# Integral image on TensorE: the next strip is turned in four quarters between the groups of prefix products

### What is the reference?

```python
integ = jnp.cumsum(jnp.cumsum(x, axis=-1), axis=-2)
...
# --- layer 2 (conv_preact) ---
x = x + _L2_conv_ref(_gn(x), L2_conv_w1_off, L2_conv_b1_off, L2_conv_w2_off, L2_conv_b2_off, L2_conv_w1_mod, L2_conv_b1_mod, L2_conv_w2_mod, L2_conv_b2_mod)
```

### Which lines change?

In a step, TensorE now runs the first group of products of the present strip, turns the first half of the next strip (two quarters in a row), runs the second group, turns the third quarter, runs the third group, turns the fourth quarter, and runs the fourth group. VectorE subtracts the first half behind the sums of the second group, and the second half behind the sums of the third group. The amount of work and its shapes stay as they are, and ScalarE's program is not touched.

```diff
--- before.py
+++ after.py
@@ -1281,14 +1281,15 @@
                 start(pe, p_ready, 4)
                 pe.wait_ge(mats_ready, 7 * (b + 1))
 
-                def tokens(n, par, load):
-
-                    pe.wait_ge(loaded[par], load * 16)
-                    for h in range(2):
-
+                def tokens(n, par, load, h, r0):
+
+                    if h == r0 == 0:
+                        pe.wait_ge(loaded[par], load * 16)
+                    if r0 == 0:
                         pe.wait_ge(t_lower, n * 2 + h)
-                        for r in range(SROWS):
-                            mm = pe.matmul(p_t[h][:, r * C:(r + 1) * C], x[par][:, r, 1 + 128 * h:129 + 128 * h], norm[:, 1:CP], start=True, stop=True)
+                    for r in range(r0, r0 + SROWS // 2):
+                        mm = pe.matmul(p_t[h][:, r * C:(r + 1) * C], x[par][:, r, 1 + 128 * h:129 + 128 * h], norm[:, 1:CP], start=True, stop=True)
+                    if r0:
                         mm.then_inc(t_ready, 1)
 
                 def begin(n0, load):
@@ -1296,11 +1297,11 @@
                     pe.wait_ge(fold_ready, (b + 1) * 2)
                     pe.matmul(p_n[:, 0:CP], fold[:], env.c("ident")[0:CP, 0:CP], start=True, stop=True).then_inc(turned, 1)
                     pe.wait_ge(norm_ready, b + 1)
-                    tokens(n0, 0, load)
+                    for h in range(2):
+                        for r0 in (0, SROWS // 2):
+                            tokens(n0, 0, load, h, r0)
 
                 def step(n, par, load, first, more):
-                    if more:
-                        tokens(n + 1, 1 - par, load if par == 0 else load + 1)
                     pe.wait_ge(t_lower, n * 2 + 2)
                     for i in range(4):
                         a, h = divmod(i, 2)
@@ -1318,6 +1319,9 @@
                             for k, (m, t) in enumerate(products):
                                 mm = pe.matmul(o, m, t, start=(k == 0), stop=(k == len(products) - 1))
                         mm.then_inc(p_ready, 1)
+                        for th, r0 in ((0, 0), (0, SROWS // 2)) if i == 0 else ((1, 0),) if i == 1 else ((1, SROWS // 2),) if i == 2 else ():
+                            if more:
+                                tokens(n + 1, 1 - par, load if par == 0 else load + 1, th, r0)
                 pipeline(pe, begin, step)
 
             @block.scalar
@@ -1346,23 +1350,20 @@
                     dve.memset(t[:], 0.0).then_inc(mats_ready, 1)
                 dve.wait_ge(mats_ready, 7 * (b + 1))
 
-                def halves(n, par):
-                    for h in range(2):
-                        dve.wait_ge(t_copied, n * 2 + h + 1)
-                        dve.wait_ge(p_ready, (n - 1) * 4)
-                        lower(dve, tok[par][1][:, h, :], p_t[h][:, 0:SROWS * C], tok[par][0][:, h, :], t_lower)
+                def half(n, par, h):
+                    dve.wait_ge(t_copied, n * 2 + h + 1)
+                    dve.wait_ge(p_ready, (n - 1) * 4)
+                    lower(dve, tok[par][1][:, h, :], p_t[h][:, 0:SROWS * C], tok[par][0][:, h, :], t_lower)
 
                 def begin(n0, load):
                     dve.wait_ge(p_ready, n0 * 4)
                     make_fold(dve, env, "c", b, fold[:], 128, fold_ready, b * 2)
                     dve.wait_ge(turned, b + 1)
                     dve.tensor_copy(norm[0:CP, :], p_n[0:CP, 0:CP]).then_inc(norm_ready, 1)
-                    halves(n0, 0)
+                    for h in range(2):
+                        half(n0, 0, h)
 
                 def step(n, par, load, first, more):
-                    if more:
-                        halves(n + 1, 1 - par)
-
                     dve.wait_ge(stored[par], load * 32)
                     if first:
                         dve.memset(acc[par][:, :, 0, :], 0.0).then_inc(carried, 1)
@@ -1384,6 +1385,8 @@
                                 ins.then_inc(chain, 1)
                                 links += 1
                         ins.then_inc(summed, 1)
+                        if more and i in (1, 2):
+                            half(n + 1, 1 - par, i - 1)
                 pipeline(dve, begin, step)
```

### What does the profiler show before the change?

The page is one execution under the profiler, slowest core; times in us unless marked ns, Lnnn a source line. Parts: engine busy times, 40 slices in busy tenths (PEclk is TensorE's granted clock), DMA queues, the critical chain, the costliest instruction groups (busy, mean ns, idle before and its releaser), DMA issues. The chain is left out here.

```text
span 24457.4 us, 439066 instructions
## 1 busy us (share of the span) xinstructions
PE 21956.4 (90%) x142360; PEld 13624.5 (56%) x142360; DVE 15551.2 (64%) x23763; ACT 7709.8 (32%) x21928; POOL 10738.6 (44%) x8568
## 2 busy tenths in 40 slices
PE   6998998899899988998999888998998978787889
PEld 4674446466544464666444646664445545555556
DVE  4445664666588856665788665667886555666654
ACT  4663330255422211555222115552221112222222
POOL 0000000277666611776666207775663056676620
PEclk9999997999998979999998799998987888898999
DMA  3320003544333325444333254442332555565543
GB/s 87 69 66 29 31 29 97 125 107 109 88 88 84 86 85 127 107 109 96 85 86 86 79 130 106 109 107 78 87 86 74 130 117 124 124 132 122 128 93 80
DMA packets 884625, 2312.40 MB, mean 95 GB/s; under 512 B 259300, under 2 KB 511464, under 8 KB 765132
## 3 DMA queue, kind: packets, MB, share of 16 engines
q1 hardware_dynamic: 463312, 1363.96, 24.5%
q0 software_dynamic: 419840, 928.94, 14.9%
HBM read 1914.87 MB, written 385.13 MB: 94 GB/s over the span
## 5 line engine op out<-in xcount | busy, mean ns | idle before, releaser
L1768 POOL DMA_INDIRECT e_got<-table,e_idx x6144 | 7913.3, 1288 | 3816.7 <-issue 1745.7
L1784 POOL DMA_INDIRECT e_got<-table,e_idx x2048 | 2536.5, 1239 | 1243.7 <-issue 633.5
L1158 DVE SCALAR_TENSOR_TENSOR b_acc<-b_z,b_dwc,b_acc 112x1024 f32<-112x1024 f32 x2112 | 2612.7, 1276 | 4.2
L517 PE MATMUL a_p_qk<-a_wst,a_stack 125*128 125x192 f32 x12288 | 2501.6, 340 | 70.8 <-issue 48.7
L517 PEld LDWEIGHTS a_p_qk<-a_wst,a_stack 125*128 125x128 f32 x12288 | 2057.9, 194 | 501.1 <-issue 435.2
L971 PE MATMUL b_p_conv<-b_z,b_diag_a 64*64 64x512 f32 x19008 | 2278.5, 599 | 4.4 <-DVE b_g_a L1172 4.4
L953 PEld LDWEIGHTS b_p_z<-const,b_ym 128*66 128x66 f32 (+2 forms) x12672 | 1595.7, 180 | 1136.7 <-issue 904.8
L1056 ACT ACTIVATE b_xp<-b_p_in 128x128 f32<-128x128 f32 x1056 | 293.2, 278 | 5325.4 <-PE b_p_in L932 4409.4
L953 PE MATMUL b_p_z<-const,b_ym 128*66 128x128 f32 (+2 forms) x12672 | 1949.4, 295 | 20.8 <-ACT b_z L1070 19.7
L1822 DVE TENSOR_TENSOR e_got<-e_got,e_wt 128x1536 f32<-128x1536 f32 x1024 | 1765.7, 1749 | 168.0 <-DMA e_got<-table,e_idx 157.2
L1144 DVE TENSOR_TENSOR b_ym<-b_p_in,b_mask 128x304 f32<-128x304 f32 x2112 | 900.7, 468 | 1175.8 <-PE b_p_in L945 1050.2
(11 more groups left out here) (293 smaller groups left out, 39744.0 us busy)
## 6 DMA issues: line engine op xcount, KB each, us to landing
e_got<-table,e_idx POOLq DMA_INDIRECT x8192
b_x<-planes SPq DMA_DIRECT2D x264, 395.1 KB
a_stack<-in_xp SPq DMA_DIRECT2D x256, 387.0 KB
c_stack<-planes SPq DMA_DIRECT2D x256, 387.0 KB
d_stack<-planes SPq DMA_DIRECT2D x256, 387.0 KB
table<-i_acc SPq DMA_DIRECT2D x256, 384.0 KB, 2.3
b_xr<-planes SPq DMA_DIRECT2D x264, 197.5 KB
planes<-b_out SPq DMA_DIRECT2D x264, 197.5 KB
```

Of the source, the lines that this page charges most:

```text
L517: m = pe.matmul(dst_, st[:, row, dx + 128 * t:dx + 128 * t + 128], wst[:, dx, 0:2 * C2], start=(dx == 0), stop=False)
L1158: dve.scalar_tensor_tensor(out=a, in0=rows, scalar=dwc[0:M[D], D, k:k + 1], in1=a, op0=ALU.mult, op1=ALU.add).then_inc(chain, 1)
L1768: pool.indirect_dma_start(out=self.got[q][:, t, c * REC:(c + 1) * REC], out_offset=None, in_=self.flat, in_offset=bass.IndirectOffsetOnAxi ...
L1784: pool.indirect_dma_start(out=self.got[q][:, t, c * REC:(c + 1) * REC], out_offset=None, in_=self.flat, in_offset=bass.IndirectOffsetOnAxi ...
```

### What were the times without the change?

| what | value |
|---|---|
| median of 3 runs | 24466.0 us (24447.51 to 24481.0) |
| profiled execution, own time | 24458.99 us |
| profiled span | 24457.4 us |
| mean granted TensorE clock | 0.916 |
| TensorE matmuls busy | 21956.4 us, 90% of the span |
| VectorE busy | 15551.2 us, 64% |
| ScalarE busy | 7709.8 us, 32% |
| GpSimd busy | 10738.6 us, 44% |

### What did the forecast say?

TensorE was taken to bound the integral stage, its time set by its clock level. Strips of 6.5 + 6.0 + 1.85 = 14.35 us make 451 us an image against about 360; four times 91 gives +365, so 24830 us, range 24700 to 24890.

### Faster or slower?

The kernel now needs 1.6% more time.

The changed kernel takes 24889.33 us (median of 8 runs, 24847.43 to 24916.51) where the kernel before, run beside it, takes 24484.73 us (8 runs, 24447.51 to 24549.04): a ratio of 1.0161, 95% interval 1.0149 to 1.0173, or 405 us more.

A forecast was written before the change was run, and what follows sets the result against it.

The forecast's parts named there:

- The clock hardly ever comes back: TensorE in the integral stage: unbroken products cut from 6 us to at most 3 us, so full speed hardly ever returns.
- the clock falls in the gap: TensorE's idle wait for the subtraction, moved behind the second group of products: the granted clock was expected to drop there.
- The gap grows by half a microsecond: TensorE's wait before the third quarter: 0.12 + 1.12 + 0.56 + 0.05 = 1.85 us, against 1.35 us before.
- A strip of 14.35 us: One strip of the integral stage at the slow clock: turning 6.5, products 6.0 and gap 1.85 us.
- +365: Growth of the integral stage over four images, in us: four times 91, from 451 against about 360 an image.
- The time: Whole changed kernel: 24830 us predicted, range 24700 to 24890, with slower given 0.86.
- The strongest way to the other side: Integral stage: evenly mixed products and turning keep full clock, 8.65 us a strip, about 24130 us; faster had chance 0.10.

### Why was the prediction right?

**The main cause.** The change keeps TensorE at 1.2 GHz (a granted clock of 0.50) through nearly the whole stage. Before, each strip ended in 28 prefix products without a break, and in most of these runs the clock rose to 2.4 GHz, 3.6 to 6.1 us after their start, so that the stage ran at a mean clock of 0.65 to 0.70. The quarters of turning (the matmuls that bring the next strip's pixels onto the partitions) cut that run to 14 products, 3.1 us, and the clock stayed at 0.50 in all four images, up to the last strip: there nothing is left to turn, the products run unbroken, and in each image the clock rose within them. Gathering the quarters into one piece behind the first group of products, with the same work and the subtractions moved along, gave back 284 of the 405 us and a clock of 0.59. The turning of a strip's second half waits for the subtraction of its first half. With that wait taken out of both orders, so that TensorE is never idle in a strip in either, the four quarters took 24605 us at 0.50, and the order before took 24276 us at 0.66: 329 us, with no wait to explain them.

**The clock hardly ever comes back**, because the unbroken run of products is cut, was the prediction's main step, and it held: 0.50 in every image. The step beside it, that the clock falls in the gap (TensorE's wait for the subtraction), missed as a reason. With the gap taken out of the changed kernel the clock was 0.50 all the same. With it taken out of the kernel before, the clock still fell 22 times in the first image, each time while a strip was turned; with the gap in place, 10 of 28 falls began in it.

**The gap grows by half a microsecond** to about 1.85 us, by VectorE's sums of the second group of products, which now stand ahead of the subtraction. The reason held; the idle time is 1.69 us, 0.34 more than before. But what the wait costs is more than its idle time: taking it out of the changed kernel gained 284 us, 2.2 us for each of 128 strips (2.0 us by the timelines), and taking it out of the kernel before gained 201 us, 1.6 us a strip. Counted this way, the difference, 83 us, is the longer wait's share, beside the 329 us of the order.

**A strip of 14.35 us** was the term that was mis-sized: it takes 14.81. The prediction added turning and products as they run in large pieces at the slow clock, 6.5 + 6.0 us, and a gap of 1.85 us. In pieces and without any wait the turning takes 6.55 us and the products 6.25, 12.80 us instead of 12.5, and the wait adds 2.0 us to that. (The 6.5 is itself a little short: the prediction's own rows give 3.43 us for half a strip turned behind a wait, and twice its rounded 3.3 is 6.6.) Over four times 31 strips the 0.46 us are 57 us more. On the other side the prediction left out that in each image the first strip's products now start ahead of turning the second strip: in the first image, from the first turned row to the first sum it takes 3779.51 - 3768.20 = 11.31 us instead of 3782.66 - 3763.04 = 19.62 us, 8.3 us less, or 33 us over four images if they are alike. It also took the first image's stage, 378 us, for all four, which took 382 us on average before, 14 us more in sum. The three nearly cancel, and the stage grew by 373 us where +365 was forecast.

**The time**, 24830 us in a range of 24700 to 24890, was met by 24889 with less than 1 us to spare; four of the eight runs lie above the range, so that it was met at all is luck. It is luck too that the forecast of +365 us is just what the two profiled executions differ by, as errors of 57, 33 and 14 us cancelled in it; that the timed runs differ by 40 us more is not explained by any trace here.

**The strongest way to the other side**, an even mixture that keeps the clock at full speed and takes about 24130 us (its own terms give some 20 us less), didn't happen, and not because of the gap: even with TensorE busy through 380 of 380 us the mixture stayed at the lower clock.

**What stays open.** Gathered behind the first group and with their wait, the quarters leave 129 us above the kernel before, at a clock of 0.59 instead of 0.68, although TensorE's cycle of turning, idle time (1.25 against 1.35 us) and 28 products is almost the same; with the wait taken out of both, the two orders agree within the intervals. So in the gathered order the wait does act on the clock, as it did not in the four quarters: taking it out brought the kernel from 1.0056 to 0.9918 of the kernel before, and the clock of the first image from 0.60 to 0.66. With the wait, 44 of the 124 long runs of the gathered order ended without a rise, against 11 of 124 in the kernel before, and where a rise came, it came 3.9 us into one run of products and 6.1 us into another. So whether and when the clock rises depends on more than the length of the run; on what else, no run here shows. Nor does any run try an unbroken length between 14 and 28 products.

### What carries over to other kernels?

Before work of two kinds is interleaved on TensorE, look at where in the stage the granted clock rises and what ran just ahead of the rise: if it is a long run of one kind, cutting that run can cost more than a wait that it is meant to fill, and it did so here (329 us for the order alone, 201 us for the whole wait) in a stage whose busy share was 88% before and after. A busy share of 100% doesn't mean a fast TensorE; read the granted clock beside it. And look at what a wait counts: here the one worth removing was a semaphore value one too high, 201 us in the kernel before, without moving any work.

### What did the runs show of the hardware?

TensorE can be busy for whole stages and stay at 1.2 GHz: with 16, 8 and 8 records of turning (66 x 48, 0.21 us from start to start) standing between 8, 6 and 14 products (128 x 192) in each strip, it was busy for 380 of 380 us at a clock of 0.50. The same instructions in two pieces per strip, 28 products and then 32 records of turning, ran at 0.66, also without a pause. And two orders with the same cycle of work on TensorE, with idle stretches of 1.25 and 1.35 us, settled at 0.59 and 0.68, so that turning the same rows behind another group of products, with no work added, moved four stages of 1527 us in all by 129 us.
